# Last layer: expert outputs written by index in token order, and the combination reads plain rows

## What was changed

A dispatched row now carries, behind its 256 numbers, the token's slots and the number of its first output row; it grows from 256 to 288 numbers. In the expert stage GpSimd marks the empty slots of a tile, VectorE counts which of the token's four slots this is, and the sum is a row number in token order; GpSimd writes the outputs to these rows, and a row of an empty slot falls out of the bounds. Row tests run two pairs ahead of the writes. Each pair is one load, with three input and four output buffers, and the loop is unrolled. The combination loads the four rows of a token as one contiguous piece, in four buffers; ScalarE makes the first product; the shared expert works on 512 tokens at a time with the hidden layer transposed from the start; and GpSimd takes the roots in five groups. Removed lines are cut out of the diff; they stand above; so are the blocks of TensorE and ScalarE in the expert stage, whose instructions stay and whose loop is unrolled, with waits on counted semaphores.

```diff
@@ -71,6 +71,7 @@
 SI = 2 * I1
 I1B = I1 - P
 RX = 2 * R1 + E1
+SLOTS1_AT, ID1_AT = 2 * R1, 2 * R1 + 8
 TILES1 = N * K1 // P + E1
 SLOTS1 = TILES1 * P
-        stop8 = sb("q_stop8", [P, NT, 8])
+        stop8, id_i = xr[:, :, SLOTS1_AT:SLOTS1_AT + 8], sb("q_id_i", [P, NT], mybir.dt.int32)
         small = sb("q_small", [P, 4, NT])
         round_i, room = sb("q_round_i", [E1, 1], mybir.dt.int32), sb("q_room", [E1, 1])
         room_to = sb("q_room_to", [E1, 2, E1])
                 v.wait_ge(v_chain, link.n)
-                v.wait_ge(masks_ready, 2)
+                v.wait_ge(masks_ready, 3)
                 v.tensor_scalar(selb[:, :, :], found, -DROP, None, ALU.is_equal).then_inc(sel_ready, 1)
                 link(v.tensor_scalar(sel, found, -DROP, None, ALU.is_equal))
                 v.wait_ge(v_chain, link.n)
+                link(v.tensor_copy(xr[:, :, ID1_AT], id_i[:, :]))
                 v.tensor_copy(route.idx[:, :, :], stop8[:, :, :]).then_inc(rows_ready, 1)
                 link(v.tensor_tensor(weight, score, sel, ALU.mult))
@@ -2658,6 +2660,7 @@
             @block.gpsimd
             def _(pool):
                 pool.iota(row_i[:, :], pattern=[[P, TILES1]], base=0, channel_multiplier=0).then_inc(row_made, 1)
+                pool.iota(id_i[:, :], pattern=[[P * K1, NT]], base=1, channel_multiplier=K1).then_inc(masks_ready, 1)
...
                         pool.indirect_dma_start(xbuf, bass.IndirectOffsetOnAxis(ap=route.idx[:, tile, k:k + 1], axis=0),
-                                                xr[:, tile, 0:2 * R1], None).then_inc(sent, 16)
+                                                xr[:, tile, :], None).then_inc(sent, 16)
                 pool.wait_ge(sent, 16 * NT * K1)
+X_BUFS = 3
+Y1_BUFS = 4
 def moe1_experts(nc, core, low, expert_of, xbuf, ybuf):
@@ -2678,282 +2685,312 @@
         sb, ps, sem = buffers(nc, ctx)
         G = range(2)
         two = lambda n, shape: [sb(f"x_{n}{g}", shape) for g in G]
...
+        xg = [sb(f"x_xg{n}", [P, 2, RX]) for n in range(X_BUFS)]
+        xgt, sg, hh, ht = two("xgt", [P, 2, P]), two("sg", [P, I1]), two("hh", [P, I1]), two("ht", [P, 2, P])
+        yo = [sb(f"x_yo{n}", [P, 2, D]) for n in range(Y1_BUFS)]
+        own_i, own = sb("x_own_i", [P, TILES1], mybir.dt.int32), sb("x_own", [P, TILES1])
+        above, rank = sb("x_above", [P, TILES1, K1]), sb("x_rank", [P, TILES1])
+        far, dest = sb("x_far", [P, TILES1]), sb("x_dest", [P, TILES1], U32)
         t_ps, h_ps, ht_ps, y_ps = ([ps(f"x_{n}{g}", [P, 512]) for g in G] for n in ("tps", "hps", "htps", "yps"))
...
         with nc.Block() as block:
             @block.sync
             def _(sp):
...
+                for i in range(NI):
+                    if i >= X_BUFS:
+                        sp.wait_ge(turned, 2 * (i - X_BUFS) + 2)
+                        sp.wait_ge(dest_made, i - X_BUFS + 1)
+                    sp.dma_start(xg[i % X_BUFS][:, :, :], xbuf[i * 2 * P + 1:(i + 1) * 2 * P + 1, :].rearrange("(g p) d -> p g d", g=2)
+                                 ).then_inc(x_in[i % X_BUFS], 16)
+            @block.gpsimd
+            def _(pool):
+                pool.iota(own_i[:, :], pattern=[[P, TILES1]], base=1, channel_multiplier=1).then_inc(own_made, 1)
+                def find_far(i):
+                    ids = xg[i % X_BUFS][:, :, ID1_AT]
+                    pool.wait_ge(x_in[i % X_BUFS], 16 * (i // X_BUFS + 1))
+                    pool.tensor_scalar(far[:, 2 * i:2 * i + 2], ids, 0.0, OUT_OF_RANGE, ALU.is_equal, ALU.mult).then_inc(far_made, 1)
+                    pool.wait_ge(far_made, 2 * i + 1)
+                    pool.tensor_tensor(far[:, 2 * i:2 * i + 2], far[:, 2 * i:2 * i + 2], ids, ALU.add).then_inc(far_made, 1)
+                find_far(0)
+                find_far(1)
+                for i in range(NI):
+                    if i + 2 < NI:
+                        find_far(i + 2)
+                    pool.wait_ge(dest_made, i + 1)
                     for g in G:
...
+                        pool.wait_ge(yo_ready, 2 * i + g + 1)
+                        pool.indirect_dma_start(ybuf, bass.IndirectOffsetOnAxis(ap=dest[:, 2 * i + g:2 * i + g + 1], axis=0),
+                                                yo[i % Y1_BUFS][:, g, :], None, bounds_check=N * K1,
+                                                oob_is_err=False).then_inc(stored[i % Y1_BUFS], 16)
+                for n in range(Y1_BUFS):
+                    pool.wait_ge(stored[n], 32 * (NI // Y1_BUFS))
             @block.tensor
             def _(pe):
...
             @block.vector
             def _(v):
...
+                v.wait_ge(own_made, 1)
+                v.tensor_copy(own[:, :], own_i[:, :]).then_inc(own_ready, 1)
+                v.wait_ge(own_ready, 1)
+                for i in range(NI + 1):
+                    if i > 0:
                         for g in G:
...
+                            n = 2 * (i - 1) + g
+                            v.wait_ge(h_turned, n + 1)
+                            if i >= 2:
+                                v.wait_ge(y_ready, n - 1)
+                            v.tensor_copy(ht[g][:, 0, :], ht_ps[g][:, 0:P]).then_inc(ht_ready, 1)
+                            v.tensor_copy(ht[g][0:I1B, 1, :], ht_ps[g][0:I1B, P:2 * P]).then_inc(ht_ready, 1)
+                    if i < NI:
+                        v.wait_ge(x_in[i % X_BUFS], 16 * (i // X_BUFS + 1))
+                        v.tensor_tensor(above[:, 2 * i:2 * i + 2, :], xg[i % X_BUFS][:, :, SLOTS1_AT:SLOTS1_AT + K1],
+                                        spread(own[:, 2 * i:2 * i + 2], [P, 2, K1]), ALU.is_gt).then_inc(above_made, 1)
                         for g in G:
...
+                            v.wait_ge(sg_ready, 2 * i + g + 1)
+                            if i >= 1:
+                                v.wait_ge(h_turned, 2 * (i - 1) + g + 1)
+                            v.tensor_tensor(hh[g][:, :], sg[g][:, :], h_ps[g][:, I1:2 * I1], ALU.mult).then_inc(hh_ready, 1)
+                        v.wait_ge(above_made, i + 1)
+                        v.tensor_reduce(rank[:, 2 * i:2 * i + 2], above[:, 2 * i:2 * i + 2, :], AX, ALU.add).then_inc(rank_made, 1)
+                        v.wait_ge(rank_made, i + 1)
+                        v.wait_ge(far_made, 2 * i + 2)
+                        v.tensor_tensor(dest[:, 2 * i:2 * i + 2], far[:, 2 * i:2 * i + 2], rank[:, 2 * i:2 * i + 2], ALU.add).then_inc(dest_made, 1)
+R_BUFS = 4
+RSTD1 = [(0, 4), (4, 8), (8, 12), (12, 15), (15, 16)]
...
 def moe1_combine(nc, core, low, route, ybuf, out):
     with ExitStack() as ctx:
         sb, ps, sem = buffers(nc, ctx)
...
         cuts = chunks(SI)
...
         v_chain = sem("o_v_chain")
         out_rows = out.rearrange("b (n p) d -> (b n) p d", p=P)
...
         with nc.Block() as block:
             @block.sync
             def _(sp):
...
+                def load(tile):
+                    if tile >= R_BUFS:
+                        sp.wait_ge(rows_added, tile - R_BUFS + 1)
+                    sp.dma_start(rows[tile % R_BUFS][:, :],
+                                 ybuf[1 + tile * P * K1:1 + (tile + 1) * P * K1, :].rearrange("(p k) d -> p (k d)", k=K1)
+                                 ).then_inc(rows_in[tile % R_BUFS], 16)
+                def store(tile):
+                    sp.wait_ge(xn_ready, tile + 1)
+                    sp.dma_start(out_rows[tile], y[:, tile, :]).then_inc(stored, 16)
+                for tile in range(NT):
+                    load(tile)
+                    if tile >= 12:
+                        store(tile - 12)
+                for tile in range(NT - 12, NT):
+                    store(tile)
+                sp.wait_ge(stored, 16 * NT)
             @block.gpsimd
             def _(pool):
...
+                for n, (a, b) in enumerate(RSTD1):
+                    pool.wait_ge(var_ready, n + 1)
+                    pool.tensor_tensor(rstd[:, a:b], mv[:, a:b, 1], core.mhalf[:, 0:1].broadcast_to([P, b - a]),
+                                       ALU.pow).then_inc(rstd_ready, 1)
             @block.tensor
             def _(pe):
...
+                def up(n):
+                    for k, (a, b) in enumerate(cuts):
+                        m = 3 * n + k
+                        if m >= 2:
+                            pe.wait_ge(ht_made, m - 1)
+                        for ps_, at in ((gate_ps, 0), (up_ps, SI)):
                             for c in range(KC):
...
+                                mm = pe.matmul(ps_[m % 2][0:b - a, :], low.s_up[:, c, at + a:at + b],
+                                               core.xT[:, c, n * 512:(n + 1) * 512], start=(c == 0), stop=(c == KC - 1))
+                        mm.then_inc(up_made, 1)
+                def down(n):
+                    pe.wait_ge(ht_made, 3 * n + 3)
+                    for j in range(2):
+                        m = 2 * n + j
+                        if m >= 2:
+                            pe.wait_ge(y_ready, 2 * (m - 2) + 2)
```

(169 more changed lines are left out.)

132 lines of the change are left out of this document (24 added, 108 removed).

## What the kernel has to compute

```python
xf = x.reshape(-1, H)
scores = softmax(xf @ gate_w.T)
tw, ti = top_k(scores, K)
tw = tw / (tw.sum(-1, keepdims=True) + 1e-20)
we = zeros((T, E)).at[arange(T)[:, None], ti].add(tw)
rg, ru = xf @ Rg.T, xf @ Ru.T
for e in range(E):
    g = silu(rg @ Ug[e].T @ Cg[e].T)
    u = ru @ Uu[e].T @ Cu[e].T
    y += we[:, e, None] * ((g * u @ Rd.T) @ Ud[e].T @ Cd[e].T)
sh = silu(xf @ s_Rg.T @ s_Ug.T @ s_Cg.T) * (xf @ s_Ru.T @ s_Uu.T @ s_Cu.T) @ s_Rd.T @ s_Ud.T @ s_Cd.T
out = layernorm(x + y + sh)
```

## The kernel as it stood

| | us |
|---|---|
| time, median of 3 | 3528.56 (3524.36 to 3529.1) |
| profiled execution, its own time | 3530.9 |
| span of the profile | 3529.2 |
| TensorE busy | 2752.8 (78%) |
| VectorE busy | 1619.0 (46%) |
| ScalarE busy | 1143.0 (32%) |
| GpSimd busy | 833.5 (24%) |

### Profiler output for the unedited kernel

The page is one execution under the profiler, slowest core; times in us unless marked ns, Lnnn a source line. Parts: engine busy times, 40 slices in busy tenths (PEclk is TensorE's granted clock), DMA queues, the critical chain, the costliest instruction groups (busy, mean ns, idle before and its releaser), DMA issues. The chain is left out here.

```text
span 3529.2 us, 49394 instructions
## 1 busy us (share of the span) xinstructions
PE 2752.8 (78%) x15801; PEld 1844.2 (52%) x15803; DVE 1619.0 (46%) x3679; ACT 1143.0 (32%) x2821; POOL 833.5 (24%) x1036
## 2 busy tenths in 40 slices
PE   6276887651972879979799797997979978989976
PEld 3132333431652558666486564865648656655544
DVE  3397001562326364654645546455464553312226
ACT  3000664110001333434334343333433333643321
POOL 0300000055333131412314114141140411520026
PEclk9576998565555789989899898998989988999998
DMA  2994000021543110110101101011010101632222
GB/s 94 127 242 114 0 0 27 0 60 11 141 136 117 55 25 2 48 25 31 24 2 48 25 31 24 2 48 25 31 24 1 36 13 53 185 115 89 89 84 89
DMA packets 294783, 202.17 MB, mean 57 GB/s; under 512 B 126642, under 2 KB 266438, under 8 KB 294615
## 3 DMA queue, kind: packets, MB, share of 16 engines
q1 hardware_dynamic: 278554, 171.52, 18.3%
q0 software_dynamic: 12800, 22.19, 2.0%
q10 hardware_dynamic: 3264, 6.29, 1.6%
HBM read 127.77 MB, written 84.08 MB: 60 GB/s over the span
## 5 line engine op out<-in xcount | busy, mean ns | idle before, releaser
L1569 PE MATMUL h_pair<-xT,h_w 128*128 128x512 f32 x768 | 359.4, 620 | 13.0 <-DMA h_w<-in_L_attn_Wqkv 13.0
L2035 DVE SCALAR_TENSOR_TENSOR h_kq<-h_pair,l_taps,h_kq 128x1021 f32<-128x1021 f32 (+2 forms) x192 | 245.2, 1281 | 102.5 <-ACT h_kq L1805 98.0
L2019 POOL TENSOR_TENSOR h_temp<-h_temp,h_rms 128x512 f32<-128x512 f32 x64 | 66.5, 1039 | 883.8 <-ACT h_rms L1887 846.9
L1569 PEld LDWEIGHTS h_pair<-xT,h_w 128*128 128x128 f32 x768 | 152.2, 200 | 190.0 <-issue 184.5
L1596 PEld LDWEIGHTS h_pair<-ones,h_temp 128*128 128x128 f32 x1024 | 152.9, 238 | 28.5 <-ACT h_temp L1824 23.8
L1596 PE MATMUL h_pair<-ones,h_temp 128*128 128x1 f32 x1024 | 151.2, 282 | 17.2 <-ACT h_temp L1824 17.2
L1580 PE MATMUL h_pair<-h_w,xT 128*128 128x512 f32 x256 | 132.1, 664 | 16.1 <-DVE h_temp L2035 16.1
L481 PE MATMUL a_sc<-a_qs,a_ks 99*128 x384 | 106.2, 349 | 43.8 <-ACT x_tok L533 17.4
L1718 PE MATMUL h_pair<-h_wo,h_temp 128*128 128x256 f32 x512 | 129.4, 396 | 11.0 <-ACT h_temp L1894 11.0
L1603 PE MATMUL h_pair<-h_kq 128*128 128x256 f32 x512 | 135.8, 428 | 0.0
L2107 DVE SCALAR_TENSOR_TENSOR h_temp<-h_temp,l_gates,h_pair 128x128 f32<-128x128 f32 x224 | 62.9, 343 | 156.8 <-PE h_pair L1695 156.8
(11 more groups left out here) (463 smaller groups left out, 6355.8 us busy)
## 6 DMA issues: line engine op xcount, KB each, us to landing
h_de<-l_into SPq DMA_DIRECT2D x8, 2048.0 KB, 7.6
m_y<-a_zero SPq DMA_DIRECT2D x1, 12288.0 KB
m_x<-a_zero SPq DMA_DIRECT2D x1, 12288.0 KB
c_rows<-m_y SPq DMA_DIRECT2D x16, 768.0 KB, 4.4
x_xg<-m_x SPq DMA_DIRECT2D x96, 128.0 KB, 2.1
m_y<-x_yo SPq DMA_DIRECT2D x96, 128.0 KB, 1.7
qk_parts<-a_parts SPq DMA_DIRECT2D x16, 384.0 KB, 3.5
a_qs<-qk_parts SPq DMA_DIRECT2D x12, 512.0 KB, 54.7
```

The costliest lines, as they stand in the source:

```text
L1569: mm = pe.matmul(to[:, a:a + 512], h_.w[:, ty, c, h * DK:(h + 1) * DK], core.xT[:, c, b * T + a:b * T + a + 512], start=(c == 0), stop=(c ...
L2019: pool.tensor_tensor(h_.og, h_.og, spread(h_.rms[:, :], [P, QH, P]), ALU.mult).then_inc(og_ready, 1)
L2035: step = v.scalar_tensor_tensor(out=to[:, d:T], in0=h_.pair[n][:, 0:T - d], scalar=tap(r, ty, h, k), in1=to[:, d:T], op0=ALU.mult, op1=ALU ...
```

## Forecast, written ahead of the run

The prediction took TensorE to bound the expert stage and GpSimd's gathers the old combination, with VectorE pacing the new one. From 3528.6 us it took 33 for the combination and 7 for the expert stage: 3489 us, range 3474 to 3507.

## Timing with the edit

New time over old: 0.9915, so faster.

The kernel takes 3497.68 us (median of 4, 3496.77 to 3504.45) against 3528.83 us: 31 us less, a ratio of 0.9915 with a 95% interval of 0.9903 to 0.9927. The time lies inside the forecast range, 8.7 us above the forecast. That it came so near is partly luck, as errors of the sum cancelled; the account follows behind the experiments.

The account below looks back on a forecast made before the run.

Parts of the forecast that it names:

- In the combination the end hangs on GpSimd: In the old combination, GpSimd's 64 gathers, 62.8 us busy with 27.8 us idle before them, set the end; removing them saves 33 us.
- the gather of a pair waits for the pair before: In the old combination, the reason given for VectorE being busy 66.47 and GpSimd 74.48 of 119 us.
- The combination at 86 us: The last layer's combination, with VectorE setting the pace, was to take 86 us instead of 119.
- VectorE's own work: In the new combination, VectorE was to be busy 63 us, against 66.47 before, losing 16 copies of weights.
- the dependent waits with the first load and the last store: In the new combination, 8 us of dependent waits and 7 us for the first load and the last store.
- the wait for the third chunk: In the new combination, the gate waits 8 us for TensorE's third chunk, four wide matmuls of 478 ns each.
- The expert stage, 0.15 us a pair: In the expert stage, unrolling gives back part of TensorE's 10% waiting: 0.15 us a pair, 7 us over 48 pairs.
- The indexed writes off the path: In the expert stage, GpSimd's two writes and row tests take about 4 us a pair, under TensorE's 5.9, off the path.
- the rival in which GpSimd's chain takes 7 us a pair and lengthens the stage: Expert stage: 7 us a pair rather than 4 adds 53 us, giving 3549 us; slower had chance 0.03.
- Larger dispatch rows cost next to nothing: Dispatch rows of 1152 instead of 1024 bytes cost next to nothing, as the weights' preparation ends beside them.

## Review

### Why the prediction was right, and where it was not

The forecast was 40 us less, 33 from the combination (the last stage, which adds the experts' rows) and 7 from the expert stage ahead of it; it came to 31 us less. **The main cause is that GpSimd no longer issues 64 gathers in the combination.** With plain loads by the sync engine put in their place in the kernel before, which leaves out the choice of rows by index, the combination fell from 117.2 to 94.0 us and the kernel from 3529.24 to 3506.77 us. The second cause is the expert stage's shorter loop, 285.0 to 269.6 us. Against them stand a longer drain of GpSimd (the instruction at a stage's end that all engines wait for), which makes the pause between the two stages 7.8 us longer, and a new wait in the combination. That the sum came within 8.7 us is partly luck: the combination gave 13.9 us less than forecast and the pause had no term, but the expert stage gave 8.5 us more, and 6.6 us came ahead of it, where nothing was forecast.

- *"In the combination the end hangs on GpSimd"* was right. The reason given was wrong: that the gather of a pair waits for the pair before. (The account of the kernel says the same; by the code a gather waits for the pair two before.) The trace shows no such wait. GpSimd issues back to back, eight gathers of about 0.96 us with 0.30 us between them, two copies of indices with 0.8 us behind each, and two roots: 12.6 to 12.9 us a pair after the first, for eight pairs in a stage of 117.2 us. The limit is its rate. A part of the gain lies at the very end: GpSimd's drain after 64 gathers ran there for 6.05 us, until 0.9 us before the end; after the change it takes 0.77 us.

- *The combination at 86 us* was too low: 98.1. VectorE's own work was put a little high (63 us; measured 58.6), and the dependent waits with the first load and the last store a little low (15 us; 18.5 are left). The term that failed is the wait for the third chunk, put at 8 us over four groups. The shared expert's hidden layer is made in three chunks for each 512 tokens, with PSUM banks for two, so that TensorE begins the third only when VectorE has gated the first. The four waits of VectorE were 3.80, 6.79, 3.79 and 6.62 us, 21.0 in sum. Each product of a chunk is two records of TensorE, so that a chunk is eight records of 512 columns, not four of 478 ns. In two groups TensorE had been idle for 0.83 and 2.12 us before the chunk and was granted its full clock (1.00, 2.4 GHz); there the eight took 3.5 us up to the start of the next product. In the other two it had been idle for 4.55 and 8.11 us and was granted 0.53 and 0.54 in the chunk, near the lower of its levels, 1.2 GHz; there they took 6.5 and 6.3 us. With three instead of two banks each for gate and up the combination took 81.2 us, 16.9 less, at the same VectorE work. The Trainium skill's page "TensorE: Matmul & The Clock Gate", in Part 1 under "What's actually happening", says that an idle array falls back to 1.2 GHz; the granted 0.53 and 0.54 after 4.55 and 8.11 us of idleness agree.

- *The expert stage, 0.15 us a pair* was the right mechanism at half its size: 15.5 us over 48 pairs, 0.32 each. Unrolling the loop of the kernel before, with nothing else changed, gave 9.6 us. Almost all of the rest lies in TensorE's reads of the expert number (which expert's weights a tile needs) from SBUF, a step that the prediction did not have: 192 reads took 63.4 us in the kernel with only the loop unrolled, and 58.2 us in the changed kernel, 303 ns in the mean and 293 at least. The trace records each read as an instruction TENSOR_LOAD. The Trainium skill's page "DMA: Bandwidth & Descriptors", under "Latency and other measured facts", puts the floor of a `tensor_load` at about 600 ns; for these reads the measured 303 ns decide.

- *The indexed writes off the path* held inside the loop: GpSimd was busy 115.4 of 269.6 us, and the rival in which GpSimd's chain takes 7 us a pair and lengthens the stage did not come: a pair took 5.6 us (269.6 over 48). It failed at the end of the stage. The prediction had no term for GpSimd's drain, which took 7.90 us after 96 indexed writes, though the last of them had landed 0.27 us before it began. With plain stores by the sync engine in their place TensorE's pause between the stages fell from 12.4 to 3.2 us. The net price of the writes was about nothing all the same (3500.80 us with plain stores, 3497.68 with the writes), as the plain stores lengthened the reads of the expert number by 10.3 us.

- *Larger dispatch rows cost next to nothing*: right on the cost, but they gave time. Widened alone, with nothing else changed, they made the kernel take 3525.81 us, a ratio of 0.9986 (0.9976 to 0.9995). That can be part of the 4.4 us that the changed kernel's profile gains ahead of the last layer, in code that is the same; 2.0 of them come ahead of the zeroing of the buffer, where wide rows alone gained nothing, and are not explained. By which transfers the wide rows gain, the runs do not show. The 2.2 us in the preparation are not explained either: profiles with wide rows gave 152.4 to 155.4 us, those with the old rows 154.6 to 154.8.

### What to carry to other kernels

Count what an engine issues, with the pauses between, before looking for the wait behind it: an engine that shows 63% busy, as GpSimd did here (74.25 of 117.2 us), can be the limit when the rest is its own issue time. When a group is worked in more chunks than there are PSUM banks, price the last chunk from the moment its bank comes free, through every engine up to the one that waits, and at the clock that TensorE will have after that wait. Moving indirect DMAs from one stage to another moves a drain with them; see whether it ends up where all engines wait.

### What the runs showed of the hardware

- GpSimd's drain at the end of a stage grew with the number of indirect DMAs in the stage, not with data still under way: 7.90 us after 96 (in two different stages), 5.28 to 6.05 us after 64, under 1.2 us after none. Without the root that fills the first 0.73 of the 6.05 us, that is 82 to 84 ns each. In the expert stage after it began 0.27 us after the last write had landed, and in the combination before 9.5 us after the last gather had.
- TensorE's read of an expert number from SBUF took 303 ns in the mean with indexed writes in the loop and 357 ns with plain stores from the sync engine (46 of 192 over 450 ns). As TensorE waits for it, the expert loop was 10.5 us longer. In the kernel with plain stores 45 reads began 0.6 to 0.8 us after the issue of a store, and these took 491 to 559 ns; the 41 that began as long after the issue of a load took 296 to 311. Stores are not the whole of it: with only the loop unrolled, 41 of the 44 reads of over 350 ns began less than 0.5 us after the issue of a load. What in the traffic lengthens a read, and stores issued at another moment, were not tried.
- Beside a DRAM buffer widened by an eighth, stages with the same code ended earlier: the first attention ended at 697.4 to 702.6 us in the four profiles with the wide buffer and at 706.5 to 707.3 in the three without, one execution each. In two of the four, 2 us of that came ahead of the zeroing of the buffer.
